# Where VectorE's score tiles, the mixing halves and the first group's division stand in a two-layer transformer kernel

## The diff under test

- `first_group`: VectorE divides group 0 right after the first polynomial term of the second half of group 1's tiles; the shifts of the queries 3 and of the rest of the queries 0 move behind it. The second `v_split` moves ahead of the first channel mix step.
- VectorE reads the fourth, fifth and sixth score tile of a group one polynomial term earlier.
- From the second group on, `v_scores` is no longer tied to units of products. It follows the scores of fixed steps of a group, `V_STEPS`, and `V_ORDER` picks which of the six tiles stands there, so that its head is the one whose row tile the triple of this step leaves free.
- The two halves of the channel mix stand at units 10 and 13 (before: 11 and 12, or 11 and 13), in the first group at 13 and 15 (before: 14 and 15). The projection in the last query block, before in three portions, is in four.

```diff
--- before.py
+++ after.py
@@ -56,23 +56,26 @@
 
 
     KV, KM = NKT - 1, NKT - 2
-    VTILES = ((KV, 0), (KV, 1), (KV, 2), (KV, 3), (KM, 0), (KM, 1))
-    NV = len(VTILES)
+    NV = 6
     TILES = HG * NKT - NV
     W = 3
     PR = 5
     GROUPS = NQ * G
-    V_UNITS = ((1, 4, 5, 7, 9, 10), (1, 3, 5, 7, 9, 10), (2, 3, 5, 6, 9, 10))
-    V_FIRST = (6, 7, 8, 10, 12, 13)
+    V_STEPS = ((4, 6, 8, 10, 13, 15), (4, 7, 9, 11, 13, 15), (5, 7, 9, 11, 13, 15))
+    V_ORDER = (((KV, 0), (KV, 1), (KV, 3), (KM, 1), (KV, 2), (KM, 0)),
+               ((KV, 2), (KV, 0), (KV, 1), (KV, 3), (KM, 1), (KM, 0)),
+               ((KV, 1), (KV, 2), (KV, 0), (KM, 1), (KM, 0), (KV, 3)))
+    V_ORDER_FIRST = ((KV, 0), (KV, 1), (KV, 2), (KV, 3), (KM, 0), (KM, 1))
+    V_FIRST = (6, 7, 8, 9, 11, 12)
     FLAG_EXP = 16
     EARLY = 4
     KEY_BANK = (0, 3, 3, 5)
     QUERY_BANK = (1, 4, 4, 3)
     NORM_BANK = (6, 6, 6, 7)
     V_VALUES = (6, 8, 7)
-    MIX_UNITS = ((11, 12), (11, 12), (11, 13))
-    MIX_FIRST = (14, 15)
-    MIX_TILES = (11, 12, 13)
+    MIX_UNITS = (10, 13)
+    MIX_FIRST = (13, 15)
+    MIX_TILES = (10, 11, 12, 13)
     EXP_BIAS = 1013283008.0
     EXP_POLY = (-1.57029483e-01, 1.23106585e+01, 2.30538527e+01, 3.76799112e+01)
     EPS = 1e-5
@@ -262,6 +265,11 @@
 
         def qk_bank(s, j):
             return bank[KEY_BANK[j] if s else QUERY_BANK[j]]
+
+        def v_tiles(k):
+            return V_ORDER[(k - 1) % 3] if k > 1 else V_ORDER_FIRST
+
+        v_at = {tiles_before(k) // W + V_STEPS[k % 3][t]: (k + 1, t) for k in range(1, GROUPS - 1) for t in range(NV)}
 
         def tile_at(m):
             if m < HG * NKT:
@@ -1033,26 +1041,27 @@
                 for t in range(3):
                     v_read(1, t)
                 v_split(1, 0)
+                v_read(1, 3)
                 v_term(0)
-                v_read(1, 3)
+                v_read(1, 4)
                 dve.wait_ge(q_in[2], 16 * (NB - 1))
                 shift_rows(2, slice(0, T))
                 v_term(1)
-                v_read(1, 4)
+                v_read(1, 5)
                 v_term(2)
-                v_read(1, 5)
-                dve.wait_ge(q_rest_in, 16 * (NB - 1))
-                shift_rows(0, slice(CH, T))
                 for j in range(NC):
                     dve.wait_ge(k_first_in[j], 16 * (NB - 1))
                 for g in range(1, G):
                     dve.wait_ge(k_in[g], 16 * (NB - 1))
                 v_scale(1, 0)
+                v_split(1, 1)
                 mix_step(0)
-                v_split(1, 1)
                 v_term(0)
+                divide(0, 0)
                 dve.wait_ge(q_in[3], 16 * (NB - 1))
                 shift_rows(3, slice(0, T))
+                dve.wait_ge(q_rest_in, 16 * (NB - 1))
+                shift_rows(0, slice(CH, T))
 
             def group(k):
 
@@ -1063,12 +1072,12 @@
                 v_scale(k, 1)
                 v_read(k + 1, 2)
                 v_split(k + 1, 0)
+                v_read(k + 1, 3)
                 v_term(0)
-                v_read(k + 1, 3)
+                v_read(k + 1, 4)
                 v_term(1)
-                v_read(k + 1, 4)
+                v_read(k + 1, 5)
                 v_term(2)
-                v_read(k + 1, 5)
                 v_scale(k + 1, 0)
                 v_split(k + 1, 1)
                 v_term(0)
@@ -1077,7 +1086,6 @@
 
             first_group()
             narrow = dve.value_load(flag[0:1, 0:1], min_val=0, max_val=1)
-            divide(0, 0)
             for k in range(1, (NQ - 1) * G):
                 group(k)
             settle()
@@ -1390,18 +1398,20 @@
             def attend_v(k):
 
                 pe.wait_ge(S["v_done"], 2 * k)
-                for t in range(HG):
-                    kt, h = VTILES[t]
-                    mm = value(k, kt, h, v_exp[k % 2][t // 3][:, CH * (t % 3):CH * (t % 3 + 1)])
+                for t in range(NV):
+                    kt, h = v_tiles(k)[t]
+                    if kt == KV:
+                        mm = value(k, kt, h, v_exp[k % 2][t // 3][:, CH * (t % 3):CH * (t % 3 + 1)])
                 mm.then_inc(S["pv_mm"], 1)
 
             def attend_mixed(k):
 
                 last = tiles_before(k + 1) - 1
                 pe.wait_ge(S["exps_done"], last // W + 1)
-                for t in range(HG, NV):
-                    kt, h = VTILES[t]
-                    value(k, kt, h, v_exp[k % 2][t // 3][:, CH * (t % 3):CH * (t % 3 + 1)])
+                for t in range(NV):
+                    kt, h = v_tiles(k)[t]
+                    if kt == KM:
+                        value(k, kt, h, v_exp[k % 2][t // 3][:, CH * (t % 3):CH * (t % 3 + 1)])
                 for h in range(2, HG):
                     mm = value(k, KM, h, pair_probs[:, (last - HG + 1 + h) % (W * PR), :])
                 mm.then_inc(S["pv_mm"], 1)
@@ -1413,14 +1423,14 @@
                                  q_stack[rows, g, r * CH:(r + 1) * CH], start=True, stop=True)
 
             def v_scores(k, t):
-                kt, h = VTILES[t]
+                kt, h = v_tiles(k)[t]
                 if t == 0:
                     pe.wait_ge(S["acc_free"], k + 1)
                     if k == 1:
                         pe.wait_ge(S["flag_ready"], 1)
                     if k < G:
                         pe.wait_ge(k_in[k], 16 * (NB - 1))
-                        pe.wait_ge(S["shifted"], k + 1 + (k > 1))
+                        pe.wait_ge(S["shifted"], k + 1)
                     if k == G:
                         pe.wait_ge(S["shifted"], G + 1)
                 else:
@@ -1479,8 +1489,7 @@
                     if i == 0:
                         for s in range(2):
                             pe.wait_ge(y_packed[s], 16 * HG * 2 * (g + 1) + 16)
-                    for t in ((0,), (1, 2), (3,))[i]:
-                        project_tile(b, g, t)
+                    project_tile(b, g, i)
 
             def extras(k, u):
 
@@ -1493,13 +1502,11 @@
                 if k == 0 and u == TPC + 1:
                     pe.wait_ge(S["v_aug_ready"], 4)
                     bound(2)
-                v_units = V_UNITS[k % 3] if k else V_FIRST
-                mix_units = MIX_TILES if k // G == 3 else MIX_UNITS[k % 3] if k else MIX_FIRST
-                if k + 1 < GROUPS:
-                    if u in v_units:
-                        v_scores(k + 1, v_units.index(u))
-                    if u in mix_units:
-                        channel_mix(k, mix_units.index(u))
+                mix_units = MIX_TILES if k // G == 3 else MIX_UNITS if k else MIX_FIRST
+                if k == 0 and u in V_FIRST:
+                    v_scores(1, V_FIRST.index(u))
+                if k + 1 < GROUPS and u in mix_units:
+                    channel_mix(k, mix_units.index(u))
                 if k and u == V_VALUES[k % 3]:
                     attend_v(k)
 
@@ -1507,6 +1514,8 @@
 
                 if n < TRIPLES:
                     scores(n)
+                if n in v_at:
+                    v_scores(*v_at[n])
                 k, u, ahead = unit
                 while k < GROUPS and unit_end(k, u) < W * (n - 1):
                     if not ahead:
```

## The program it belongs to

```python
def _L1_attn_ref(x, w_qkv, w_out):        # x: (1, 2048, 128), 16 heads of 8
    q, k, v = split(x @ w_qkv) into heads
    att = softmax(einsum('bhqd,bhkd->bhqk', q, k) / sqrt(8))
    return merge(einsum('bhqk,bhkd->bhqd', att, v)) @ w_out

def _L1_ffn_ref(x, W_r, W_k, W_v, mu_r, mu_k):
    xr = mu_r * x + (1.0 - mu_r) * x_prev
    xk = mu_k * x + (1.0 - mu_k) * x_prev
    return sigmoid(xr @ W_r.T) * (square(relu(xk @ W_k.T)) @ W_v.T)

xn = layernorm(x)
out = x + _L1_attn_ref(xn, ...) + _L1_ffn_ref(xn, ...)
```

## Baseline

| | us |
|---|---|
| median of 3 runs (573.95 to 575.73) | 575.09 |
| the profiled execution, own time | 573.89 |
| its span | 572.2 |
| TensorE matmuls busy (share of the span) | 517.6 (90%) |
| ScalarE busy | 494.7 (86%) |
| VectorE busy | 463.1 (81%) |
| GpSimd busy | 74.8 (13%) |

### Its profile

One profiled execution on the slowest core, in us unless ns is written; L12 is line 12 of the kernel. 1 busy time (PEld: TensorE's weight loads), 2 busy tenths in 40 slices (PEclk: granted clock), 3 DMA queues, 4 the chain that ended last, 5 costly groups with the idle time before them and its releaser, 6 DMA issues.

```text
span 572.2 us, 10375 instructions
## 1 busy us (share of the span) xinstructions
PE 517.6 (90%) x3869; PEld 162.9 (28%) x3869; DVE 463.1 (81%) x588; ACT 494.7 (86%) x514; POOL 74.8 (13%) x95
## 2 busy tenths in 40 slices
PE   6998997589879999999999999999999999999986
PEld 6538996432111111111111111111111112121212
DVE  6699993673899897987988888989888988979822
ACT  2288774289969999999999999999999999999994
POOL 7257777210010000000000000000000000000000
PEclk9998999799979999999999999999999999999999
DMA  8324665206100000000000000000000000001000
GB/s 266 104 58 139 183 173 108 79 25 161 32 5 2 6 1 5 1 6 2 6 1 5 1 6 3 5 5 1 6 1 6 2 5 1 6 1 42 2 23 20
DMA packets 17171, 21.52 MB, mean 38 GB/s; under 512 B 3261, under 2 KB 10207, under 8 KB 17121
## 3 DMA queue, kind: packets, MB, share of 16 engines
q1 hardware_dynamic: 15648, 18.29, 11.6%
q0 software_dynamic: 1472, 2.56, 1.8%
HBM read 12.51 MB, written 3.60 MB: 28 GB/s over the span
## 4 chain that ended last, share of the span: by engine, by line
PE 35%; ACT 32%; issue 21%; DVE 7%; DMA 3%; POOL 1%; SPq 0%; ACTq 0%; DVEq 0%; POOLq 0%
ACT probs L646 29%; PE psum L1376 13%; PE psum L1412 7%; PE psum L1230 3%; PE psum L1244 3%; PE psum L1461 2%; PE psum L1463 1%; POOL moe L498 1%; DVE region_q L1005 1%; PE psum L1139 1%; PE psum L1449 1%; DVE xn L710 1%; DMA buf_b<-rows,take_row 1%; DMA moe<-buf_b,put_row 1%; DVE stats L697 1%
## 5 line engine op out<-in xcount | busy, mean ns | idle before, releaser
L646 ACT ACTIVATE probs<-psum 128x1536 f32<-128x1536 f32 x312 | 422.2, 1516 | 15.6 <-PE psum L1412 15.4
L1376 PE MATMUL psum<-probs,v_aug 128*9 128x512 f32 x1868 | 252.5, 598 | 0.0
L1412 PE MATMUL psum<-region_k 32*128 32x512 f16 x1024 | 139.7, 385 | 29.7 <-ACT probs L646 24.4
L1005 DVE SCALAR_TENSOR_TENSOR region_q<-region_q 128x1536 f32<-128x1536 f32 x90 | 157.2, 1746 | 1.1
L1412 PEld LDWEIGHTS psum<-region_k 32*128 32x128 f16 x1024 | 31.7, 91 | 270.3 <-ACT probs L646 241.6
L993 DVE TENSOR_SCALAR region_q<-psum 128x512 int32<-128x512 f32 x90 | 61.8, 686 | 22.4 <-PE psum L1412 22.3
L1011 DVE SCALAR_TENSOR_TENSOR wkv_in<-region_q 128x1536 f32<-128x1536 f32 x30 | 52.5, 1749 | 0.0
L1376 PEld LDWEIGHTS psum<-probs,v_aug 128*9 128x9 f32 x1868 | 28.9, 88 | 70.9 <-issue 58.8
L1376 PE MATMUL psum<-wkv_in,v_aug 128*9 128x512 f32 x180 | 31.1, 594 | 0.0
L999 DVE TENSOR_SCALAR region_q<-region_q 128x1536 int32<-128x1536 int32 x30 | 28.8, 960 | 2.0
L1001 DVE TENSOR_SCALAR region_q<-region_q 128x1536 int32<-128x1536 int32 x30 | 29.5, 984 | 1.0
(11 more groups left out here) (185 smaller groups left out, 387.7 us busy)
## 6 DMA issues: line engine op xcount, KB each, us to landing
region_q<-in_expert_w SPq DMA_DIRECT2D x23, 256.0 KB
region_k<-wkv_in SPq DMA_DIRECT2D x18, 128.0 KB, 2.6
region_q<-in_expert_w SPq DMA_DIRECT2D x1, 2048.0 KB, 9.5
xs<-in_x SPq DMA_DIRECT2D x4, 256.0 KB, 3.7
rows<-xn SPq DMA_DIRECT2D x4, 256.0 KB, 5.7
region_k<-row_const SPq DMA_DIRECT2D x2, 512.0 KB, 9.0
buf_b<-moe SPq DMA_DIRECT2D x4, 256.0 KB, 3.8
xn<-y_work SPq DMA_DIRECT2D x60, 16.0 KB
```

The source lines that it names most:

```text
L646: act.activation(pair_probs[:, s:s + w, :], psum[:, b:b + w, :], ACT.Exp, scale=math.log(2.0) / UNIT).then_inc(S["exps_done"], 1)
L1005: step(dve.scalar_tensor_tensor(v_sum, v_sum if i else v_mant, EXP_POLY[i], v_mant, ALU.add, ALU.mult))
L1376: return pe.matmul(bank[6 + k % 2][32 * h:32 * h + HD + 1, :], v_aug[:, kt, HG * (k % G) + h, :], p, start=(kt == 0), stop=(kt == (KM if k ...
L1412: return pe.matmul(bank[b], k_stack[rows, g, P * kt:P * (kt + 1)], q_stack[rows, g, r * CH:(r + 1) * CH], start=True, stop=True)
```

## A guess before measuring

From 119 us on, TensorE and ScalarE, both nearly full, hand each other score tiles; TensorE waits beyond about one step become ScalarE idle time. 575.1 - 4.5 (turn) - 3 (later groups) = 567.6 us, range 563.0 to 572.5 us.

## Measured

Run time went down by 0.89%.

The changed kernel takes 569.65 us (568.71 to 570.09, 4 runs) against 574.61 us before, a ratio of 0.9911 with a 95% interval of 0.9888 to 0.9933. Run again beside the experiments it took 568.18 us against 574.94 us, a ratio of 0.9888 (0.9869 to 0.9907). It is faster by 5.0 us in the first comparison and 6.8 us in the second.

What follows compares the result with a forecast made beforehand.

Steps and rivals of the forecast that it cites:

- TensorE's wait for the transpose bounds the turn: Turn from group 0 to group 1: TensorE waits 4.06 us for the transpose, and ScalarE then idles 5.49 us.
- The transpose comes 3 to 4 us earlier: Turn from group 0 to 1: shifts, idle time and slowed L1001 leave VectorE's way; transpose starts near 160 us, from 163.67.
- the earlier shift, 0.6 us: VectorE before the transpose at the first turn: a shift of about 0.6 us, counted among the time taken out.
- 4.5 us at the turn, with no fall of the clock: Turn from group 0 to 1: ScalarE's gap shrinks by about 4.5 us, as TensorE needn't come back from a lowered clock.
- 3 us in the later groups: Later groups: 3 us credited from free fourth scores with mixing halves apart; ScalarE shows just 7.4 us of idle time.
- A fourth score in a free row tile for each of the six tiles, 18 us of TensorE time: Later groups: fourth score costs nothing, 6 x 0.21 = 1.3 us of TensorE a group, 18 us over 14 groups.
- The case against, a first mixing half that waits for a polynomial term: 14 groups: first mixing half one unit earlier, TensorE waits some 1.1 us each, 15 us, about 583 us; slower: 0.05.

## Review

### Why the prediction was right, and which of its terms were off

The forecast was 575.1 - 4.5 - 3 = 567.6 us, a range of 563.0 to 572.5 us and 0.88 for faster. The kernel took 569.65 us against 574.61 us in one comparison (ratio 0.9911, 0.9888 to 0.9933), and 568.18 us against 574.94 us in another (0.9888, 0.9869 to 0.9907). The main cause of the gain is the turn from the first group to the second, where VectorE's transpose, which frees a bank for TensorE, now comes 3.5 us earlier: with only the first group's part of the change (the division early, the second split ahead of the mixing step, two shifts behind the division) the kernel took 570.29 us against 574.94 us, 4.65 us less, and its later groups took 350.35 us as before (350.32).

- **TensorE's wait for the transpose bounds the turn: right.** The prediction took ScalarE's largest gap to come from this wait. Before, TensorE waited 4.06 us there and ScalarE lost 5.49 us; after, 0.77 and 0.91 us.
- **The transpose comes 3 to 4 us earlier: right.** Counted from the fourth exponential it started at 163.67 - 128.69 = 34.98 us before and at 161.54 - 130.05 = 31.49 us after, 3.49 us earlier. The larger piece is the second split ahead of the mixing step. With the division early and the split back behind the mixing step, the stretch from the 4th to the 43rd exponential took 59.54 us, against 56.84 us with the split ahead and 61.38 us before: 2.7 us for the split and 1.8 us for the two shifts behind the division. The transpose itself moved by 2.70 us for the split (from 33.80 to 31.10 us) and by 1.18 us for the shifts (from 34.98 us); the lower clock behind TensorE's wait has a share of both stretches, which no run separates. The forecast also counted the earlier shift, 0.6 us, as in the way. By itself it was not: with it moved and the split left late, VectorE's idle time ahead of the mixing step only grew from 1.65 to 2.18 us. Its time is saved only together with the split, which fills this idle time, and which leaves GpSimd's squaring to run beside another operation, so that the split's second operation takes 0.96 us and not 1.68 us.
- **4.5 us at the turn, with no fall of the clock: the size held in one trace and not in the other.** Measured are 4.43 us and 2.90 us. The step that was missed is what comes next: the two shifts of 1.24 us, moved behind the division, now stand ahead of the first read of the next group's tiles, and TensorE waits 1.16 us for it. In one execution the granted clock then fell, to a mean of 0.64 from 168 to 172 us (full speed is 2.4 GHz, the other level 1.2 GHz), a unit of products took 1.90 us instead of 1.04 us, and the turn was 1.53 us longer; in the other the clock stayed at 1.00, as it did in two variants of the kernel with the same two waits, 0.77 and 1.16 us. The Trainium skill, on the page "TensorE: Matmul & The Clock Gate", Part 1, says that the chip judges activity by a window that runs free of the kernel and that the result varies from run to run; the two traces of the changed kernel agree, 0.64 and 1.00 with the same waits. With the shifts behind the third read, the 1.16 us became 0.30 us, yet the kernel took 567.92 us against 568.18 us: another gap, of 1.01 us before the next group, took the time back.
- **3 us in the later groups: right in size, and mostly for the reason given.** The reason was a fourth score that costs TensorE nothing in a free row tile, with the mixing halves apart. The stretch from the 43rd to the 295th exponential went from 350.32 to 347.54 us, 2.8 us. With one fixed order of tiles, which leaves 19 instead of 55 of the 84 tiles a free row tile, it takes 349.10 us: the order gives 1.55 us. The Trainium skill, on the page "TensorEngine Tiling (Array Packing)", Key Properties, has different tiles load and multiply in parallel; the trace agrees, with 0.39 us for four scores in four row tiles and 0.60 us with two in one. With the mixing halves side by side it takes 348.27 us, so their spread gives 0.7 us there, of which 0.3 us is given back at the turn; that kernel was no slower, 568.24 us. What is left, about 0.5 us, would be the fixed steps and the earlier reads; that is a subtraction, no run shows it.
- **A fourth score in a free row tile for each of the six tiles, 18 us of TensorE time: too high.** The score line's busy time fell by 139.7 - 130.4 = 9.3 us. Of the 78 blocks of exactly four scores from 185 us on, 51 took 0.39 to 0.40 us, and 13 of 78 had done so before; that is 38 x 0.21 = 8.0 us. The sum did not rest on it, because it credited only what ScalarE's idle time could give.
- **The case against, a first mixing half that waits for a polynomial term: did not happen.** ScalarE's idle time behind the scores from 200 to 560 us fell from 7.4 to 3.8 us, and the mixing halves waited for no read of VectorE in that stretch, where before the first half (L1461) had waited 1.5 us in four places. A smaller wait of another kind came: ScalarE waited 0.6 us in three places for the second half. The rows of the changed kernel (L1461 and L1463 are L1471 and L1473 there) name only "issue":

```profile
PEld psum L1473 <- issue: 1.4, 6, 0.2
PEld psum L1471 <- issue: 1.4, 6, 0.2
```

Between the forecast of 7.5 us and the 5.0 and 6.8 us of the two comparisons stand two things in the traces. The clock explains 1.5 us of the turn in the trace that shows its fall; how often it fell in the other executions, whose traces were not kept, is not known. And where the program is the same before and after, the changed kernel's two traces are longer: by 1.4 and 1.9 us up to the fourth exponential, and by about 0.5 us behind VectorE's last operation, at the store of the output. Such stretches differ from trace to trace (128.25 to 131.09 us for the first), and why is open. Without them the turn and the later groups gave 5.7 and 7.2 us, so 7.5 us was nearly right for the trace with the full clock.

### What to carry to other kernels

Where one engine's short operation frees a buffer that another waits for in order, look at what stands ahead of it in program order: an operation that fills an idle wait ahead of it leaves the path with its whole duration (here the split, 0.95 + 1.68 us, with which the transpose came 2.70 us earlier), while an operation taken away ahead of such a wait may only lengthen the wait. What is moved behind the short operation delays the next hand-over. When the paced engine (here ScalarE) shows few microseconds of idle time, take that as the cap of what a relief of its partner can give: TensorE lost 7.4 us of work, and 1.55 us arrived. Cut traces at the same instruction of the paced engine, not at the start, to compare stretches: in three traces with the new later groups the stretch from the 43rd to the 295th exponential took 347.54 to 347.56 us, where the spans were 564.8 to 568.3 us.

### What the runs showed of the hardware

GpSimd and VectorE slowed each other at one place. Rows of the kernel before, and one of the changed kernel:

```profile
158.11 0.95 DVE L999 TENSOR_SCALAR region_q<-region_q 128x1536 int32<-128x1536 int32 x1
158.34 1.62 POOL L521 TENSOR_TENSOR buf_a<-buf_a 128x512 f32<-128x512 f32 x1 [35.85 <-DVE buf_a L958]
```

```profile
159.87 1.75 DVE L1013 SCALAR_TENSOR_TENSOR region_q<-region_q 128x1536 f32<-128x1536 f32 x1
```

In the kernel before, GpSimd's square started inside L999 and took 1.62 us, and VectorE's next int32 operation in SBUF (L1001, 128 x 1536), which started inside the square, took 1.68 us, against 0.96 us in the 29 other places. In the changed kernel the square started inside L1013, an fp32 operation with two tensor inputs that took 1.75 us as elsewhere, and the square took 2.42 us, against 1.04 us in its three other places. In each case the one that started second was slowed. An estimate from these rows, that it does its own time only after the first has ended, gives ends of 160.10, 160.92 and 162.66 us; they were 159.96, 160.78 and 162.52 us. The Trainium skill, on the page "SBUF — State Buffer", section on who interferes with whom, puts contention between engines at the ports that GpSimd and VectorE share; these rows agree in that each engine was slowed beside the other, and they don't show the port itself.

Behind a wait of 4.06 us of TensorE the granted clock was 0.50 for 4 us (164 to 168 us), and behind one of 2.86 us it was 0.57 (164 to 168 us of that trace). Behind waits of 0.77 and 1.16 us, 5 us apart, it fell in one trace of the changed kernel (0.64 from 168 to 172 us) and stayed at 1.00 in the other, and in the traces of two variants with the same waits.
